# A decoder layer with experts: the last, half-empty block of the output product shared by two passes

## The edit

The output product of a tile takes 17 matmuls. The two halves of the last block of w2 now both hold the 64 tail rows, so `w_h` has high over high; `w_l` has low over high, by two separate loads of 64 partitions. The tail block of `hidT_l` holds the high part of the hidden tail in its rows 0 to 63 and the low part in rows 64 to 127. One matmul over all 128 rows then makes high by low plus low by high, and one over 64 rows makes high by high. To fill the halves, VectorE computes the tail of `hid` twice (a 64-column multiply for each tile, in place of one memset before the loop), ScalarE copies 64 rows into `hidT_l`, and VectorE subtracts block 4 and the lower half of block 5 apart. An expert's weights come in 10 loads instead of 8. The whole diff, but for constants of the semaphore counts (128 becomes 16 * LOADS):

```diff
+TAIL = INTER - (ITILES - 1) * P
+LOADS = 10
...
                 for w, of in ((w_h, wf_hi), (w_l, wf_lo)):
                     for c in range(4):
                         cols = slice(c * PART, (c + 1) * PART)
+                        if w is w_l and c == 3:
+                            cols = slice(c * PART, WF - HID)
                         sp.dma_start(w[:, e % SLOTS, cols].bitcast(F32),
-                                     of[:, e * WF + c * PART:e * WF + (c + 1) * PART]).then_inc(s_ew, 16)
-                sp.wait_ge(s_ew, 128 * (e + 1))
+                                     of[:, e * WF + cols.start:e * WF + cols.stop]).then_inc(s_ew, 16)
+                for p0, of in ((0, wf_lo), (TAIL, wf_hi)):
+                    sp.dma_start(w_l[p0:p0 + TAIL, e % SLOTS, WF - HID:WF].bitcast(F32),
+                                 of[p0:p0 + TAIL, (e + 1) * WF - HID:(e + 1) * WF]).then_inc(s_ew, 16)
+                sp.wait_ge(s_ew, 16 * LOADS * (e + 1))
...
+                    nc.scalar.activation(hidT_l[par][0:TAIL, 5, :], ps_o[0:TAIL, P:2 * P], ACT.Copy)
                     nc.scalar.activation(hidT_h[par][:, 4:6, :].rearrange("p k t -> p (k t)"), ps_o[:, 0:2 * P],
                                          ACT.Copy).then_inc(s_hTh[1], 1)
...
-                dve.wait_ge(s_ch, 2)
+                dve.wait_ge(s_ch, 1)
...
-            nc.vector.memset(hid[:, INTER:HPAD], 0.0).then_inc(s_ch, 1)
-            dve.wait_ge(s_ch, 1)
...
+                        if c == 1:
+                            tt(hid[:, INTER:HPAD], act_h[:, INTER - TAIL:INTER],
+                               sc_all[:, 2 * c + 1, HB - TAIL:HB], ALU.mult)
                         tt(hid[:, c * HB:(c + 1) * HB], act_h[:, c * HB:(c + 1) * HB],
                            sc_all[:, 2 * c + 1, 0:HB], ALU.mult).then_inc(s_hm[c], 1)
...
-                    for b, (bank, ks) in enumerate(((ps_s, slice(0, 4)), (ps_o, slice(4, 6)))):
+                    for b, (bank, ks) in enumerate(((ps_s, slice(0, 4)), (ps_o, slice(4, 5)))):
                         dve.wait_ge(s_hTh[b], i + 1)
+                        if b == 1:
+                            tt(hidT_l[par][TAIL:P, 5, :], ps_o[TAIL:P, P:2 * P], hidT_h[par][TAIL:P, 5, :],
+                               ALU.subtract)
...
-                    passes = [(x, w, k) for x, w in ((hidT_h, w_l), (hidT_l, w_h), (hidT_h, w_h))
-                              for k in range(ITILES)]
-                    for n, (x, w, k) in enumerate(passes):
+                    last = ITILES - 1
+                    passes = [(x, w, k, P) for x, w in ((hidT_h, w_l), (hidT_l, w_h), (hidT_h, w_h))
+                              for k in range(last)]
+                    passes += [(hidT_h, w_h, last, TAIL), (hidT_l, w_l, last, P)]
+                    for n, (x, w, k, rows) in enumerate(passes):
                         col = W13 + k * HID
-                        ins = mm(ps_x[:, 0:HID], x[nxt][:, k, :],
-                                 w[:, bass.ds(at1, 1), col:col + HID].rearrange("p a n -> p (a n)"),
+                        ins = mm(ps_x[:, 0:HID], x[nxt][0:rows, k, :],
+                                 w[0:rows, bass.ds(at1, 1), col:col + HID].rearrange("p a n -> p (a n)"),
                                  start=(n == 0), stop=(n == len(passes) - 1))
...
-            np.pad(f["L0_ffn_w2"].transpose(0, 2, 1), ((0, 0), (0, HPAD - INTER), (0, 0)))
+            np.concatenate([f["L0_ffn_w2"].transpose(0, 2, 1),
+                            f["L0_ffn_w2"].transpose(0, 2, 1)[:, INTER - TAIL:]], axis=1)
             .reshape(E, ITILES, P, HID).transpose(0, 2, 1, 3).reshape(E, P, ITILES * HID)], axis=2)
```

More of the change, by code:

```diff
@@ L1125, in _ @@
             tt(place[:, :], expert[:, :], wrap[:, :], ALU.add)
-            ts1(need[:, :], expert[:, :], 128.0, 128.0, ALU.mult, ALU.add)
+            ts1(need[:, :], expert[:, :], 16.0 * LOADS, 16.0 * LOADS, ALU.mult, ALU.add)
             table_step(ts1(halves_of[:, 1, :], numbers[:, 0:MIN_TILES], 2.0, end[:, E - 2:E - 1],
@@ L1493, in weights_of @@
             def weights_of(i):
-                return (pe.value_load(one(need, i), min_val=128, max_val=128 * E),
+                return (pe.value_load(one(need, i), min_val=16 * LOADS, max_val=16 * LOADS * E),
                         pe.value_load(one(place, i), min_val=0, max_val=SLOTS - 1))
```

## The computation

```python
for e in range(NUM_EXPERTS):
    h = silu(x @ w1[e].T) * (x @ w3[e].T)
    out = out + combine[:, e:e + 1] * (h @ w2[e].T)
```

## Baseline

| what | value |
|---|---|
| time, median of 3 runs | 548.86 us (547.0 to 549.45) |
| the profiled execution's own time | 547.34 us |
| its span in the profile | 545.6 us |
| TensorE matmul busy | 498.3 us, 91% of the span |
| TensorE weight loads busy | 445.3 us, 82% |
| VectorE busy | 317.3 us, 58% |
| ScalarE busy | 223.8 us, 41% |
| GpSimd busy | 117.6 us, 22% |
| lines 1509 and 1534 in the chain that ended last | 14% and 8% of the span |

### Its profile

How to read it: one execution, slowest core, us unless ns; L and a number is a source line. 1 busy time by engine, 2 the same in 40 slices (tenths; PEclk the granted TensorE clock), 3 DMA queues, 4 the chain that set the end, 5 groups by cost and what they waited for, 6 DMA issues and landing times.

```text
span 545.6 us, 11478 instructions
## 1 busy us (share of the span) xinstructions
PE 498.3 (91%) x3956; PEld 445.3 (82%) x3957; DVE 317.3 (58%) x623; ACT 223.8 (41%) x404; POOL 117.6 (22%) x173
## 2 busy tenths in 40 slices
PE   7999989999999999999999798888899999999910
PEld 6889879888888797888988577777899999999910
DVE  5366483774855837648557778755354444444346
ACT  4464454454444544545445555521323222323200
POOL 2021121220201111202023434664000000000264
PEclk9999999999999999999999889997999999999975
DMA  6828899796896976858956677852019686991133
GB/s 208 285 74 295 273 371 285 238 344 203 265 335 201 310 231 193 293 165 268 313 184 239 262 310 292 306 188 88 21 41 357 217 325 231 360 363 41 58 99 126
DMA packets 55756, 126.30 MB, mean 231 GB/s; under 512 B 11440, under 2 KB 30384, under 8 KB 55728
## 3 DMA queue, kind: packets, MB, share of 16 engines
q1 hardware_dynamic: 48144, 116.36, 61.4%
q10 hardware_dynamic: 6048, 5.38, 3.0%
q0 software_dynamic: 1536, 4.20, 2.4%
HBM read 72.92 MB, written 53.00 MB: 231 GB/s over the span
## 4 chain that ended last, share of the span: by engine, by line
PE 71%; DVE 9%; DMA 7%; issue 6%; ACT 3%; POOL 2%; SPq 0%; ACTq 0%; POOLq 0%; DVEq 0%
PE ps_qkgv L1257 16%; PE ps_qkgv L1509 14%; PE ps_y L1309 8%; PE ps_y L1534 8%; PE ps_qkgv L1269 7%; DMA wf_raw<-in_wf 6%; PE ps_o L1294 3%; DVE wf_l L925 3%; PE ps_s L1283 2%; PE ps_y L1411 2%; PE ps_o L1241 2%; PE ps_s L1550 2%; POOL v_all L779 1%; PE ps_y L1369 1%; PE ps_qkgv L1427 1%
## 5 line engine op out<-in xcount | busy, mean ns | idle before, releaser
L711 POOL TENSOR_TENSOR sq_acc<-sq_acc,o_sq 128x512 f32<-128x512 f32 x30 | 44.7, 1491 | 212.7 <-ACT o_sq L523 210.1
L1257 PE MATMUL ps_qkgv<-xh,w_l 128*128 128x512 f32 x192 | 65.7, 423 | 0.0
L1257 PE MATMUL ps_qkgv<-xh,w_h 128*128 128x512 f32 x192 | 59.6, 391 | 1.5 <-ACT w_h L485 1.5
L1257 PE MATMUL ps_qkgv<-xl,w_h 128*128 128x512 f32 x192 | 60.0, 394 | 0.0
L925 DVE TENSOR_TENSOR wf_l<-wf_raw,wf_h 128x1162 fp32r<-128x1162 f32 x30 | 55.1, 1836 | 0.0
L877 DVE SCALAR_TENSOR_TENSOR go<-tg,ps_o 128x512 f32<-128x512 f32 x32 | 22.0, 688 | 45.9 <-issue 27.1
L536 ACT ACTIVATE wf_h<-wf_raw 128x1162 fp32r<-128x1162 f32 x30 | 35.3, 1177 | 22.6 <-DMA wf_raw<-in_wf 22.6
L1257 PEld LDWEIGHTS ps_qkgv<-xh,w_h 128*128 128x128 f32 x192 | 36.0, 188 | 9.9 <-ACT w_h L485 1.6
L1257 PEld LDWEIGHTS ps_qkgv<-xl,w_h 128*128 128x128 f32 x192 | 36.1, 188 | 8.1
L1509 PE MATMUL ps_qkgv<-w_l,xt_h 128*128 x160 | 40.2, 332 | 1.5 <-DVE xt_l L1194 1.5
L1190 DVE TENSOR_TENSOR hid<-act_h,ps_qkgv 128x352 f32<-128x352 f32 x40 | 20.8, 522 | 35.5 <-ACT act_h L642 35.4
(11 more groups left out here) (226 smaller groups left out, 1114.6 us busy)
## 6 DMA issues: line engine op xcount, KB each, us to landing
wf_raw<-in_wf SPq DMA_DIRECT2D x30, 581.0 KB, 5.9
wf_hi<-wf_h SPq DMA_DIRECT2D x30, 581.0 KB, 6.4
wf_lo<-wf_l SPq DMA_DIRECT2D x30, 581.0 KB, 3.3
w_h<-wf_hi SPq DMA_DIRECT2D x32, 544.0 KB, 5.5
w_l<-wf_lo SPq DMA_DIRECT2D x32, 544.0 KB, 9.4
x_sorted<-zero SPq DMA_DIRECT2D x8, 1024.0 KB, 7.6
w_raw<-in_wa SPq DMA_DIRECT2D x16, 384.0 KB, 6.1
y_sorted<-zero SPq DMA_DIRECT2D x3, 1024.0 KB, 7.9
```

Of the source, the lines that this page charges most:

```text
L711: nc.gpsimd.tensor_tensor(half, half, o_sq[s % 2][:, :], ALU.add).then_inc(s_sqa, 1)
L1257: ins = mm(bank[:, :], w[:, k, which, :], x[:, k, toks], start=(i == 0), stop=(i == len(passes) - 1))
```

## On the chip

Change in run time: +1.0%.

The changed kernel takes 553.59 us (median of 20 runs, 551.18 to 558.46) against 547.9 us for the kernel before (20 runs, 546.28 to 553.34): ratio 1.0105, 95% interval 1.0082 to 1.0127. It is slower by about 5.8 us (0.0105 x 547.9).

What follows compares the result with a forecast made beforehand. The prediction took TensorE, busy without a gap, to bound the expert loop: 2.4 us saved less 0.35 us at the loop's ends gives 2.05 us off 548.86 us, so 546.8 us, with a range of 544.6 to 549.6.

Steps and rivals of the forecast that it cites:

- TensorE bounds the expert loop without a gap: In the expert loop, from 400 to 513.6 us, TensorE is busy without a gap, its clock granted in full.
- one matmul less shortens every stage by its pitch: In the output product, one matmul less saves 0.12 us on each of twenty tiles, 2.4 us in all.
- its strongest way to slower: At the 64-row matmul's two edges weight loads lose their overlap: 7.6 us, time about 554 us; chance of slower 0.12.
- the work added beside TensorE hides in the loop: Added ScalarE and VectorE work hides in the full loop; costs about 0.2 us at first stage, 0.15 at last product.
- the two extra loads of each expert: Loads of 64 KB in the expert loop; TensorE waits for no load there, so nothing was counted for them.

## Looking back

### Why the prediction was wrong

The kernel became slower by 1.05% because the one matmul over 64 rows stands among matmuls over 128 rows: at each of the two changes of form TensorE no longer loads the next weights behind the running matmul. There the load starts with its own matmul, where it starts 0.10 to 0.12 us ahead of it elsewhere in the stream. That costs 0.39 us per tile, against 0.12 us for the matmul saved. With that one matmul over 128 rows and all else of the change kept, the loss was gone (546.22 us, ratio 0.9993 to the kernel before).

- The prediction held that TensorE bounds the expert loop without a gap. That was right: 113.60 us busy in 113.60 both before and after.
- It held that one matmul less shortens every stage by its pitch, 0.12 us, so 2.4 us for 20 tiles. This step failed. It priced the 17 that stay at the old pitch, although one of them had a form that no row of the old loop showed. The stage grew from 6.86 to 7.11 us; over 20 tiles that is 5 us, and with 0.4 us at the ends of the loop about 5.5 us, inside the measured 4.5 to 7.0 us (0.0082 and 0.0127 of 547.9). With 128 rows in that one matmul and all else of the change kept, the stage took 6.74 us, the predicted 0.12 less than before. So the saving of a removed matmul was sized rightly; the price of the odd one was left out.
- It named this very mechanism as its strongest way to slower: two edges per tile, a weight load of about 0.19 us laid bare at each, about 554 us. Measured were 0.37 us per tile in a kernel that differs from the one before by that matmul's rows and the places of the three tail matmuls alone (553.61 us, ratio 1.0128), and 553.59 us for the change. The mechanism and its total were right, and it was given a chance of 0.12. The total is not laid out as two loads of 0.19 us, though: three steps of 0.12 us became 0.22, 0.30 and 0.23, and with three 64-row matmuls one behind the other each change lengthened its own step and the next by about 0.1 us. What should have raised that chance: the forecast needed the 64-row matmul to be free, and no row of the loop bore that out, while the price if it was not free was three times the saving.
- The Trainium skill, TensorEngine Tiling (Array Packing), Tiling Modes, Key Properties, states: "Changing tiling mode (not just tile) drains the TensorE". The traces agree in that the cost goes with the changes: with three 64-row matmuls one behind the other a stage lost 0.39 us, as with one alone (0.37), and with the three apart 1.14 us. The page gives no duration for it, and no row here shows whether TensorE empties first or only the load comes late.
- The prediction held that the work added beside TensorE hides in the loop and costs about 0.35 us at its ends. Hidden it was, with hid complete at 461.13 us and read at 462.40; the ends cost 0.13 and 0.30 us, 0.43 together. For the two extra loads of each expert it counted nothing, and they cost nothing that shows: with them the stage still fell to 6.74 us once all matmuls had 128 rows.

One thing stayed below the forecast even without the 64 rows: with 128 rows throughout, the kernel should have gained 2 us and gained 0.4 us (interval: 1.6 us faster to 0.9 us slower). In its profiled execution 1.8 us of the saving can be found. Two stages of the loop took 7.06 and 7.02 us instead of 6.74, 0.6 us more together: in the first, hid was complete only 0.10 us ahead of the transposes (400.56 and 400.66), so the added work of VectorE may have held them; in the second, hid had been complete for 1.13 us, and no row shows a cause. Another 1.2 us lie in the last product, which ran at a lower clock. Here are the windows around it (stretch, length, busy time and instructions of PE, PEld, DVE, ACT and POOL, granted clock, DMA share, GB/s), first of the kernel before, then of that kernel:

```profile
520.00:522.60 2.60, 2.44 (x18) 2.24 (x18) 0.07 (x1) 0.00 (x0) 1.99 (x3) 1.00 0.37 107
```

```profile
519.00:522.70 3.70, 3.60 (x17) 3.39 (x17) 0.06 (x1) 0.00 (x0) 2.43 (x3) 0.59 0.38 110
```

The granted clock was 1.00 in the one and 0.59 in the other, most of it the lower level of 1.2 GHz instead of 2.4; the product took 3.65 instead of 2.46 us in the chain of waits. TensorE had been idle for 2.70 us ahead of it (2.40 before). The changed kernel's profile shows the same, 0.59 and 4.05 us after 2.70 us of idling. The kernel before with one 64-row matmul took 2.86 us for its last product at 1.00; less one matmul of 0.12, the lower clock cost the changed kernel about 1.3 us in that execution. With it the sum above is 6.8 us, still inside the measured 4.5 to 7.0; how many of the other executions had it is not known. Whether the added 0.30 us of waiting brings the lower clock is open: the kernel before with three 64-row matmuls apart had waited 2.40 us and was granted 0.50, while the same kernel with one, and with three together, had also waited 2.40 us and was granted 1.00. This was seen in one profile of each and was not tried by itself. It does not decide the loss: the kernel with one 64-row matmul lost 1.28% without it.

### What to carry to other kernels

Price the matmuls that stay as well as those that go: in this loop, where TensorE is busy throughout and loads its weights ahead, a matmul over 64 rows was no cheaper than a full one (0.12 us among its like), and changing the row form there and back cost 0.37 to 0.39 us, as much as three full matmuls. In such a stream keep zero-padded blocks at 128 rows; where short ones can't be avoided, gather them into one run, so that the pair of changes is paid once (0.39 us for three together, 1.14 for three apart). When a forecast needs an operation to cost the same in a form that the trace doesn't have, that is its weakest term, and the chance of the other side follows from it.

### What the runs showed of the hardware

- A change between 128-row and 64-row matmuls takes away the lead of the next weight load: load and matmul start together, where the load leads by 0.10 to 0.12 us in a stream of one form. With three 64-row matmuls one behind the other the step into the 64 rows took 0.21 us and the step out of them 0.21, against 0.12 in the stream.
- The step behind a change is long too, though its load leads again: 0.22 us after the change into 64 rows (465.31 to 465.53) and 0.23 after the change back (465.86 to 466.09). With a single 64-row matmul the step out is also the step behind the change in, and took 0.30 to 0.31 us.
- Halving the rows made neither the load nor the matmul shorter in a stream: the 64-row load took 0.18 to 0.19 us and the 128-row load 0.19, and both forms ran at a pitch of 0.12 us among their like (465.53 to 465.65 for 64 rows).
